# One batch's norm and rotation earlier in VectorE's program, other unread products, and expert blocks after nine groups

### Which function is being tuned?

```python
xn = _layernorm(x)                        # x: 4 batches x 512 rows x 128
# attention, 16 heads of 8, 4 key/value groups, causal
qkv = xn @ w_qkv
q, k, v = split(qkv)                      # per head
q, k = _rope(_l2_qk_norm(q)), _rope(_l2_qk_norm(k))
out = softmax(where(causal, q @ k.T * scale, -1e30)) @ v
attn = out @ w_o
# experts, 2 of 8 for each row
gate_out = xn @ Wg.T
top_v, top_i = top_k(gate_out, 2); probs = softmax(top_v)
ffn = sum over e of w_e * ((silu(xn @ W1[e].T) * (xn @ W2[e].T)) @ W3[e].T)
x = x + attn + ffn
```

### What does the change do?

The second batch's norm stands right after the last layer norm in VectorE's program, and its rotation ahead of the taking of the ranks; both left the list `PACK`. The preparation and transposes of the third and fourth batch stand behind other tiles. `WARM` names other signals and a number of products for each. The expert blocks follow nine groups in place of eight; ahead of them come five products after each of two signals from GpSimd's scatters, and after them two score tiles are issued at once.

```diff
-            (5, 4): [("tr", 2, 0)], (6, 0): [("tr", 2, 1)], (6, 2): [("tr", 2, 2)], (6, 4): [("tr", 2, 3)],
-            (7, 0): [("tr", 2, 4)], (7, 2): [("tr", 2, 5)],
-            (8, 1): [("qkv", 3, 0)], (8, 4): [("qkv", 3, 1)],
-            (10, 0): [("tr", 3, 0)], (10, 2): [("tr", 3, 1)], (10, 3): [("tr", 3, 2)], (10, 4): [("tr", 3, 3)],
-            (11, 0): [("tr", 3, 4)], (11, 2): [("tr", 3, 5)],
+            (6, 2): [("tr", 2, 0)], (6, 3): [("tr", 2, 1)], (6, 4): [("tr", 2, 2)], (7, 0): [("tr", 2, 3)],
+            (7, 2): [("tr", 2, 4)], (7, 3): [("tr", 2, 5)],
+            (9, 1): [("qkv", 3, 0)], (9, 4): [("qkv", 3, 1)],
+            (11, 0): [("tr", 3, 0)], (11, 1): [("tr", 3, 1)], (11, 2): [("tr", 3, 2), ("tr", 3, 3)],
+            (11, 3): [("tr", 3, 4), ("tr", 3, 5)],
...
-        PACK = {(2, 4): (1, 0), (3, 0): (1, 1), (3, 1): (1, 2), (3, 3): (1, 3),
-                (4, 1): (2, 0), (4, 2): (2, 1), (4, 4): (2, 2), (5, 0): (2, 3),
-                (8, 4): (3, 0), (9, 0): (3, 1), (9, 1): (3, 2), (9, 2): (3, 3)}
-        BLOCKS_AFTER = 2 * G1
+        PACK = {(3, 0): (1, 2), (3, 1): (1, 3),
+                (4, 1): (2, 0), (4, 2): (2, 1), (5, 3): (2, 2), (5, 4): (2, 3),
+                (9, 4): (3, 0), (10, 0): (3, 1), (10, 1): (3, 2), (10, 2): (3, 3)}
+        BLOCKS_AFTER = 2 * G1 + 1
...
         WARM = {
-            "norm0": ["added", "measured", "rooted"],
-            "rows": ["den", "inverse", "part1", "part2"],
-            "layout0": ["laid_q"],
-            "norm23": ["measured23", "rooted23"],
-            "layout1": ["placed", "squares1", "root1", "scaled1", "turned1"],
+            "norm0": [("rooted", 4)],
+            "rows": [("inverse", 8), ("part1", 8), ("part2", 2)],
+            "layout0": [("turned", 4), ("parted", 6)],
+            "norm23": [("measured23", 18), ("rooted23", 8)],
+            "layout1": [("placed", 6), ("routed", 12), ("parted1", 9)],
         }
...
-                for name in WARM[place]:
+                for name, times in WARM[place]:
                     pe.wait_ge(beat_set, beat_no(name))
-                    stream(dst)
-                    stream(dst)
+                    for _ in range(times):
+                        stream(dst)
...
+                    if k == 1 and c in (11, 13):
+                        pool.sem_inc(scatter_beat, 1)
...
-                    if not stop:
+                    if not stop and n != BLOCKS_AFTER * NT:
                         score_tile(n + 1)
...
-                        for _ in range(3):
+                        for _ in range(4):
                             stream(bank(7))
...
+                    for done in (1, 2):
+                        pe.wait_ge(scatter_beat, done)
+                        for _ in range(5):
+                            stream(bank(7))
                     block_matmuls(pe, 1)
                     pe.wait_ge(blk[1]["xl"], NB1)
                     pe.wait_ge(blk[1]["act"], NB1)
+                    score_tile(n + 1)
+                    score_tile(n + 2)
                     pe.wait_ge(blk[1]["aT"], NB1 + 1)
                     pe.wait_ge(blk[1]["yb"], NB1 + 2)
-                    score_tile(n + 1)
...
+            pack_norm(1)
             for gi in range(GROUPS):
...
+                    if (gi, t) == (2, 4):
+                        pack_rotate(1)
                     for piece in BEHIND.get((gi, t), ()):
                         take_piece(piece)
```

More of the change, by code:

```diff
@@ L278, in build @@
         beat_set = sem("beat_set")
+        scatter_beat = sem("scatter_beat")
         kvw_ps, kvw_out = sem("kvw_ps"), sem("kvw_out")
@@ L353, in build @@
         WARM = {
-            "norm0": ["added", "measured", "rooted"],
-            "rows": ["den", "inverse", "part1", "part2"],
-            "layout0": ["laid_q"],
-            "norm23": ["measured23", "rooted23"],
-            "layout1": ["placed", "squares1", "root1", "scaled1", "turned1"],
+            "norm0": [("rooted", 4)],
[3 more added lines that the diff above has]
+            "layout1": [("placed", 6), ("routed", 12), ("parted1", 9)],
         }
-        BEATS = [name for names in WARM.values() for name in names]
+        BEATS = [name for beats in WARM.values() for name, _ in beats]
         def beat_no(name):
@@ L1406, in place @@
                 last.then_inc(routed[l], 1)
+                beat("routed" if l else None)
             for l in range(2):
@@ L1498, in pack_norm @@
                     v.wait_ge(sh_act, 2 * B)
-                beat({1: "squares1"}.get(b))
                 link(V.tensor_tensor(tA, qk, qk, ALU.mult))
@@ L1502, in pack_norm @@
                 rsqrt(nn)
-                beat({1: "root1"}.get(b))
                 link(V.tensor_tensor(nt[:, 0:nn], nv[:, 0:nn], ny[:, 0:nn], ALU.mult))
@@ L1510, in pack_rotate @@
             def pack_rotate(b):
-                beat({1: "scaled1"}.get(b))
                 qk, tA, tB = (pack_room(b)[:, i * 640:(i + 1) * 640] for i in range(3))
@@ L1522, in pack_split @@
             def pack_split(b):
-                beat({1: "turned1"}.get(b))
+                beat({0: "turned"}.get(b))
                 tA, tB = (pack_room(b)[:, i * 640:(i + 1) * 640] for i in (1, 2))
@@ L1533, in pack_lay @@
             def pack_lay(b):
-                beat({0: "laid_q"}.get(b))
+                beat({0: "parted", 1: "parted1"}.get(b))
                 s1, s2, s3 = parts_of(b)
@@ L1585, in _ @@
                 if last_one:
-                    layer_norm1(0, 1, 0, WARM["norm0"])
+                    layer_norm1(0, 1, 0, (None, None, "rooted"))
                 v.wait_ge(den_ps, b + 1)
@@ L1589, in _ @@
                 v.wait_ge(den_out, b + 1)
-                beat("den" if last_one else None)
                 link(V.reciprocal(rr, dsb))
@@ L1687, in _ @@
             finish0(B - 1)
-            layer_norm1(2, 2, 0, [None] + WARM["norm23"])
+            layer_norm1(2, 2, 0, (None, "measured23", "rooted23"))
+            pack_norm(1)
             for gi in range(GROUPS):
```

### Where does the old version spend its time?

One profiled execution on the slowest core, in us unless ns is written; L12 is line 12 of the kernel. 1 busy time (PEld: TensorE's weight loads), 2 busy tenths in 40 slices (PEclk: granted clock), 3 DMA queues, 4 the chain that ended last, 5 costly groups with the idle time before them and its releaser, 6 DMA issues.

```text
span 517.2 us, 9777 instructions
## 1 busy us (share of the span) xinstructions
PE 428.6 (83%) x3316; PEld 296.4 (57%) x3325; DVE 316.4 (61%) x922; ACT 242.1 (47%) x404; POOL 143.3 (28%) x134
## 2 busy tenths in 40 slices
PE   0897999999998998978695953859899998939995
PEld 0777769677685667648441621424378886414443
DVE  5941566787814657889997388083177786490072
ACT  2351340521525551540472440747866665718983
POOL 1200000006603003688065017771000000677200
PEclk9998999999999999999787795679999999979999
DMA  9990000001201221001122001111022231121102
GB/s 260 363 342 0 1 1 0 2 1 41 62 2 51 77 61 43 15 26 27 38 127 82 2 6 46 54 50 32 1 68 83 82 87 58 43 50 52 27 21 63
DMA packets 38712, 31.65 MB, mean 61 GB/s; under 512 B 4240, under 2 KB 36368, under 8 KB 38416
## 3 DMA queue, kind: packets, MB, share of 16 engines
q1 hardware_dynamic: 32656, 22.20, 13.7%
q0 software_dynamic: 3072, 6.30, 4.3%
q10 hardware_dynamic: 2944, 2.59, 1.6%
HBM read 18.75 MB, written 12.32 MB: 60 GB/s over the span
## 4 chain that ended last, share of the span: by engine, by line
PE 55%; DVE 30%; ACT 6%; issue 5%; DMA 2%; ACTq 0%; DVEq 0%
PE ps L890 7%; PE ps L509 6%; PE ps L1165 6%; PE ps L492 5%; PE ps L486 4%; PE ps L1074 3%; PE ps L1147 3%; PE ps L1130 3%; PE ps L501 3%; DVE nt L1287 2%; DMA arenaA<-in_wfc 2%; PE ps L1150 2%; ACT arenaA L866 2%; DVE arenaA L1608 2%; PE ps L479 1%
## 5 line engine op out<-in xcount | busy, mean ns | idle before, releaser
L866 ACT ACTIVATE arenaA<-ps 128x1024 f32<-128x1024 f32 x80 | 80.2, 1039 | 32.8 <-PE ps L1150 32.6
L667 POOL DMA_INDIRECT xs<-sorted_y,slot x32 | 33.2, 1037 | 141.3 <-DMA sorted_y<-yb 132.6
L774 ACT ACTIVATE arenaA<-ps 128x1024 f32<-128x1024 f32 x32 | 32.8, 1025 | 70.0 <-PE ps L890 70.0
L1165 PE MATMUL ps<-arenaA,arenaC 128*32 128x256 f32 (+2 forms) x640 | 50.5, 410 | 0.6 <-ACT arenaA L866 0.6
L509 PEld LDWEIGHTS ps<-experts,aT 128*128 128x128 f32 x248 | 34.7, 190 | 20.1 <-issue 18.8
L559 DVE TENSOR_TENSOR act<-sg,ps 128x256 f32<-128x256 f32 x62 | 26.1, 421 | 32.4 <-ACT sg L429 31.9
L661 POOL DMA_INDIRECT sorted_x<-xs,slot x16 | 15.8, 984 | 105.4 <-DVE xs L1614 100.8
L661 POOL DMA_INDIRECT sorted_x<-xn,slot x32 | 34.0, 1063 | 38.6 <-DVE slot L1403 29.2
L509 PE MATMUL ps<-experts,aT 128*128 x248 | 39.1, 280 | 2.5 <-ACT aT L433 2.5
L890 PE MATMUL ps<-high,low 128*128 128x512 f32 x144 | 39.4, 411 | 0.0
L1147 PE MATMUL ps<-arenaA 64*128 64x512 bf16 (+3 forms) x256 | 33.7, 323 | 5.5 <-ACT arenaA L747 2.9
(11 more groups left out here) (225 smaller groups left out, 865.0 us busy)
## 6 DMA issues: line engine op xcount, KB each, us to landing
xb<-sorted_x SPq DMA_DIRECT2D x62, 64.0 KB, 1.8
sorted_y<-yb SPq DMA_DIRECT2D x62, 64.0 KB, 1.6
experts<-in_experts SPq DMA_DIRECT2D x1, 3072.0 KB, 18.7
sorted_x<-zero SPq DMA_DIRECT2D x1, 2496.0 KB, 23.8
experts<-in_experts SPq DMA_DIRECT2D x1, 2048.0 KB, 7.3
sorted_x<-zero SPq DMA_DIRECT2D x1, 1472.0 KB, 16.6
x<-in_x SPq DMA_DIRECT2D x4, 256.0 KB, 6.3
experts<-in_experts SPq DMA_DIRECT2D x1, 1024.0 KB, 5.8
```

Source lines behind the costliest of these rows:

```text
L667: pool.indirect_dma_start(out=dst(c), out_offset=None, in_=y_dr[l][:, :], in_offset=bass.IndirectOffsetOnAxis(slot[l + k][:, c:c + 1], 0)) ...
L774: nc.scalar.activation(dst, pair_banks(n), fn).then_inc(unit_out, 1)
L866: nc.scalar.activation(pT[:, n % 4, :].rearrange("p (a n) -> p a n", a=2), pair_banks(n), ACT.Exp, scale=float(1.0 / np.sqrt(np.float32(HD ...
L1165: last = nc.tensor.matmul(bank(4 + gi % 2)[VW * hh:VW * hh + VW, q0:q1], v9[:, b * CPB + kc, g, :], pT[:, (gi * NT + t) % 4, c0:c0 + q1 - q0],
```

### How fast was the old version?

| what | value |
|---|---|
| median of three runs | 518.25 us |
| the profiled execution: its time, its span | 519.04 us, 517.2 us |
| busy: TensorE, VectorE, ScalarE, GpSimd | 83%, 61%, 47%, 28% of the span |
| the chain that ended last: TensorE, VectorE, ScalarE, issue | 55%, 30%, 6%, 5% |
| the exponentials of the score tiles (line 866) | 80, mean 1039 ns |
| TensorE's granted clock, 280 to 285, 285 to 290 and 290 to 295 us | 0.50, 0.84, 0.50 |
| TensorE's granted clock, 310 to 330 us, in each 5 us | 0.50 |

### What did the forecast say?

The second half's first stretch was taken as a chain through VectorE with TensorE waiting; from 518.25 us, -8.0 - 4 + 0.6 - 0.7 - 2 = -14.1 us gave 504 us, range 497 to 511 us.

### Did it help?

The edit saved 1.4% of the run time.

The changed kernel takes 510.99 us (median of 4 runs, 510.31 to 511.76) beside 518.32 us for the kernel before (4 runs): ratio 0.9864, 95% interval 0.9841 to 0.9888. The forecast was 504 us with a range of 497 to 511. The direction was right; the measured time lies at the very end of the range, and the gain, 7.3 us, is half of the forecast 14.1 us.

A forecast was written before the change was run, and what follows sets the result against it.

The forecast's parts named there:

- two steps of the second batch's preparation left the chain through VectorE: Around the routing: norm (7.0 us) fits VectorE's wait for logits, rotation hides about 1 of 2.6 us; -8.0 us together.
- TensorE's clock: Around last norm and routing: unread products keep full speed, so logits, transposes and scores gain about 4 us.
- The slower outcome that the forecast feared: Clock stays low, 53 products around norm and routing (27 us) lie on the path: about 524 us; chance of slower 0.04.
- the last nine: Before the second batch's transposes: nine products, roughly 0.22 us each at full clock, outlast 1.4 us of copies: +0.6 us.
- an earlier addition of the first batch's result: In the second half, the first batch is added earlier than before: -1 us.
- the ninth group ahead of the blocks: One group moved from behind the expert blocks to ahead of them: neutral, 5 x 1.04 us each way.
- The long idle time of TensorE for this preparation: Behind the last batch's preparation: wait comes seven tiles later, 2 x 1.04 us less but 1.4 us longer for copies, -0.7 us.
- Two score tiles issued at once: Right after the expert blocks: two score tiles issued at once bring -1 us.

### Why was the prediction right in its direction and wrong in its size?

**The main cause of the gain: two steps of the second batch's preparation left the chain through VectorE.** The forecast gave them 8.0 us: the norm (7.0 us) whole, because VectorE was idle for 10.83 us waiting for the gate's logits, and 1.0 of the rotation's 2.6 us. That step held. That the projection would be there for the norm was said from rows of VectorE that do not show it; the changed trace does, where the norm starts at 280.11 us without a wait. In that trace 1.13 us of the wait are left and the split follows the routing directly. With the two steps put back alone the kernel took 523.16 us beside 518.73 us for the kernel before, where the whole change gives a ratio of 0.984 to 0.986: without them the rest of the change is a loss of 0.65%. In the trace they are worth 7.1 us at the start of the lay-out, and 8.3 us at the second batch's transposes behind it. The norm fitted only just: with the steps put back but the new unread products in place, the logits came earlier and the wait for them was 7.36 us long.

**TensorE's clock: right in kind, its size not settled.** The forecast had the unread products keep the clock at full speed and bring about 4 us, less 0.6 us by which the last nine, ahead of the second batch's transposes, outlast VectorE's copies. The clock rose but was not held throughout: it was 1.00 from 280 to 285 us and from 310 to 315 us, where it had been 0.50, but 0.73 and 0.58 in the two stretches of 5 us from 285 to 295 us, where it had been 0.84 and 0.50, and 0.72 from 305 to 310 us. The slower outcome that the forecast feared, all the products at half clock and on the path, did not come about. With the 53 products around the last norm and the routing left out, the transposes of the third batch's rows took 1.09 us in place of 0.63 us, and the profiled execution, the slowest of four, needed 4.2 us more up to the seventh group's result. By time the kernel took 513.19 us, a ratio to the kernel before with an interval of 0.9830 to 0.9944, which overlaps that of the changed kernel.

The last nine products cost at least what was put down. In the changed kernel the transposes begin 2.54 us after the lay-out's first copy (308.58 and 311.12 us); without the products they begin 1.56 us after it, so the nine cost 1.0 us in this pair of traces, and 0.6 to 1.0 us with the other profiled executions that have the early steps and the products. In the changed trace TensorE is busy with products from 303.82 us on, part of that time at the clock of 0.72, and so comes late to the last nine. The Trainium skill, page "TensorE: Matmul & The Clock Gate", section "Wait — 56ns, not 53.3ns?", has matmuls of 512 columns start 215.7 ns apart at full clock and 426.7 ns at half. The traces agree: nine products more (17 in place of 8, 3.83 in place of 1.90 us) took 1.93 us in the changed kernel, 0.214 us each; at a clock of 0.50, two took 1.03 us in the kernel before and nine took 4.02 us in the run with the two steps put back, 0.427 us for each of the seven more.

**Up to the seventh group's result the sum was close, in part by luck.** Forecast were -8.0 - 4 + 0.6 us and -1 us for an earlier addition of the first batch's result, -12.4 us. Measured were -9.74 us up to the second batch's transposes and -1.77 us from there to the transposes of the seventh group's result, -11.5 us. The addition has no visible share in it: in the two runs with the blocks after eight groups again, which also put it back behind the third batch's lay-out, the second stretch took 46.07 and 46.26 us, in the two profiles of the changed kernel 46.61 and 45.63 us. TensorE had waited only 0.29 us for it before the change (353.30 us). The two stretches together were 7.8 us longer with the two steps put back and 4.2 us longer with the 53 products left out, which already comes to more than the 11.5 us.

**The step that failed: the ninth group ahead of the blocks was called neutral, "5 x 1.04 us each way".** That took a group for its five exponentials. From the seventh group's result to the blocks, the ninth group cost 7.84 us; from the first score behind the blocks to the end, it gave back 5.59 us in the best pair of traces and 3.6 us in others. A late group that carries no further work takes 6.06 us from one result's transposes to the next (492.43 to 498.49 us in the changed kernel). Against that, the ninth group cost 1.8 us too much ahead of the blocks and gave back 0.5 to 2.5 us too little behind them; up to 2.0 us of the latter goes with the clock, which came back later in some executions of the same instructions. Three readings point to where the rest went; no run tests them one by one.
- Ahead: the third batch's last two transposes now stand in the eighth group's third and fourth tile and share one bank, and the ninth group's first score waits for ScalarE to empty it. TensorE idles 0.65 and 1.21 us there (358.98 and 360.81 us), together about what the group cost too much.
- Behind: the group that holds the last batch's projection now also has the second batch's output transposes and projection. VectorE starts the last norm 10.03 us after the first score (446.51 - 436.48), where it started 8.80 us after it (448.74 - 439.94).
- The long idle time of TensorE for this preparation, which the forecast wanted 0.7 us shorter, is 7.75 us in place of 7.96: two tiles more run ahead of it, but the preparation starts later, and it must now reach through the first copies of the lay-out (1.56 us).

With the blocks after eight groups again, and the later batches' steps back with them, the kernel took 508.24 us.

**The step that was missing: ten unread products directly on the path.** They stand between the ninth group and the blocks and wait for two signals of GpSimd's scatters, which the forecast did not weigh. GpSimd's last scatter in the changed kernel is this row of its timeline:

```profile
347.56 0.97 POOL L662 DMA_INDIRECT sorted_x<-xn,slot  x1 [0.30 <-issue]
```

TensorE comes to the products at 369.35 us, so no wait is left to be filled, and they take 2.10 us. With them alone left out, the stretch ahead of the blocks was 1.73 us shorter, the clock at the blocks' start was 1.00 all the same and the blocks were no slower. The time of that run, 511.06 us, did not show it: in its profiled execution 2.2 us were lost ahead of everything the change touches and 2.0 us behind the blocks, where the clock came back later.

**What was right behind the blocks.** Two score tiles issued at once were put at 1 us; the stretch from the blocks' start to the first score shrank by 0.76 us. No run undid this step alone.

Together: from the seventh group's result on the forecast had -1.7 us, and the trace has +3.5 us: +9.56 us up to the blocks, -0.76 us in them and -5.26 us behind them. That is 5.2 of the 6.1 us by which the sum of the stretches, -8.0 us, missed -14.1 us. With the moved group and the ten products both undone, the kernel took 507.52 us on a chip where the changed one took 509.88 us and the kernel before 519.09 us. Its profiled execution is 5.1 us shorter than that of the changed one, 3.9 us of it from the seventh group's result on. So the two costs are shown in the trace; by time the medians show 2.4 us of them, with intervals that just overlap.

### What carries over to other kernels?

Find the engine whose program order holds up the chain, and look for a wait of its own ahead of it that the data of a later step would allow to fill: here 7 us of norm, moved into a wait of VectorE for the logits, was the largest part of the gain. An unread product pays only where TensorE really waits; compare when its signal comes with when TensorE gets there, or it lies on the path: the ten ahead of the blocks took 0.21 us each and cost 1.7 us together. A block of work that is moved across another is never priced by its own instructions: read what stands at its two ends, which buffers its first instruction waits for, and whether the idle time behind it shrinks or only moves.

### What did the runs show of the hardware?

- From the first score behind the expert blocks to the end, the same instructions took 68.6 and 68.8 us in two executions of the changed kernel, and 70.3 to 70.6 us in three executions of kernels whose program is the same there. In this stretch TensorE waits 7.4 to 7.8 us for the last batch's preparation. In the two shorter executions the granted clock averaged 0.76 and 0.74 in the 8 us after that wait and 1.00 in the next 10 us, in the three longer ones 0.64 to 0.66 and 0.83. So what the clock cost behind one wait of about 8 us changed from execution to execution by nearly 2 us, as much as one of the effects sought.
- VectorE's first copy of the last batch of layer 0, ahead of everything the change touches, lay between 207.28 and 209.48 us in the eight profiled executions. Differences below about 2 us had to be read from stretches, not from spans.
